# Weight packing in the projections: the rounding constant from two ScalarE activations in place of a VectorE operation

## The chip, the cores and the metric

The kernel runs on one Trainium2 chip, on all 8 cores, each with the same program on its own slice of the data: core 2b + h computes half h (512 of the 1024 rows) of batch b. There is no exchange between cores. The metric is the device time of the slowest core in microseconds, the median of several runs.

## The reference, cut to what matters

One transformer layer: cross-attention over 1601 context rows, then a gated feed-forward network whose weights and activations are rounded to FP4 in groups of 16.

```python
x = x + xattn(layernorm(x), ctx)          # 16 heads of 64, q from x, k and v from ctx
x = x + ffn(layernorm(x))

def fp4_quant_dequant(x):                 # groups of 16 along the last dimension
    scale = maximum(max(abs(xb)) / 6.0, 1e-12)
    xn = xb / scale
    idx = searchsorted([0.25, 0.75, 1.25, 1.75, 2.5, 3.5, 5.0], abs(xn))
    q = [0, 0.5, 1, 1.5, 2, 3, 4, 6][idx] * sign(xn) * scale
def ffn(x):
    h = silu(fp4_linear(x, w_gate)) * fp4_linear(x, w_up)
    return fp4_linear(h, w_down)
```

The rounding to the FP4 grid is done by adding and subtracting a constant that depends on the exponent of the normalised value: max(2^e, 1) times 1.5 x 2^22. The addition pushes the bits that the grid does not have out of the mantissa, and the subtraction leaves the rounded value. This study is about how the constant for the weights is made.

## The kernel before, in words

The program has four stages: `project` (L248), `attend` (L722), `project_out` (L1163) and `ffn` (L1390). Each stage is a block of five engine programs, and a stage begins when all engines have ended the one before. The change is in `project`.

**What `project` does.** It computes k, v and q for the core and stores them in DRAM, split into a high and a low float32r part, three products each (high x high, high x low, low x high). The output is cut into blocks, listed in `outs` (L259 to L264): 32 K blocks (0 to 31: two halves of the features, four column ranges of 448, 384, 384 and 386, four row groups), 26 V blocks (32 to 57), 8 Q blocks (58, 59, 60 and, further on, five more). A block is 12 matmuls. Between the Q blocks stand short "max" units: score products of the first two heads, of which only the maximum is kept (the first four, 61 to 64, stand behind block 60 and ahead of the fourth Q block, 65).

**Order of the engines, block for block.** TensorE fills one of six PSUM banks (OB, L319) and goes on when the block six before has been evicted (L515). ScalarE runs over the blocks (L576): it waits for the product and for the store that last used one of the four staging tiles (L580), and evicts the high half (L586 for V, L588 for K and Q). VectorE then subtracts the high half from the bank and gets the low half (L688, L690), and SP stores the block. Some blocks carry extra work, listed in `beside` (L272 to L279): splitting the next weight half into high and low (on ScalarE L562, on VectorE L605; the low half frees the buffer, and SP then loads the next 1 MB of weights, L353, on the same queue as the stores), the layer norm of x at block 36, and four transposes of x behind blocks 49, 51, 53 and 55 (TensorE L534, high half ScalarE L599, low half VectorE L701). TensorE has one bank for the transposes, so the second turn waits for the low half of the first (L532).

**Packing.** Beside this, 19 pieces of the feed-forward weights are packed: 11 of 1024 columns (gate and up) and 8 of 704 (down). POOL loads a piece (three slots). VectorE runs seven steps on it (`quant`, L632): 0 the largest absolute value of each group (L642), 1 the scale (L644), 2 its reciprocal (L646), 3 a shrink factor (L648), 4 the product with it (L650), 5 the bitwise AND that keeps the exponent (L655), 6 the maximum with 1 and the product with ROUND_AT (L657). POOL then adds and subtracts the constant (L465, L467) and writes the grid value as bfloat16. It loads the piece three further on behind that (L470). Step 5 waits until POOL has packed the piece two before (L654), as there are two tiles for the constant.

**Which block gets which step** is planned by hand-set costs: from block 6 to block 60, the spare VectorE units of each block are summed (7 for a K block, 9 for a V block, less 2 and less the cost of the extra work) and the list of all steps is cut in proportion:

```python
    DVE_WORK = {"ctx": 6, "w": 8, "norm": 18, "turn": 2}
        spare = (7 if outs[o][0] in (0, 1) else 9) - 2 - sum(DVE_WORK[what] for what, _ in beside[o]) - debt
    steps_at = [steps[len(steps) * share[o] // share[-1]:len(steps) * share[o + 1] // share[-1]] for o in range(NO)]
```

VectorE takes the steps of a block behind its subtraction and its extra work (L704).

**POOL's end of the stage.** Ahead of the last two pieces POOL waits until all others are packed and the product of block 57 is made (L457, L458), and clears the tiles of the first head (`clear`, L182 to L198); TensorE's first max unit needs them (L499). After the last piece it clears those of the second head.

Of the kernel before, what the change touches and what calls it, by code (L numbers as in the profile page):

```python
# [16 lines left out]
ALU = mybir.AluOpType  # L17
ACT = mybir.ActivationFunctionType
AX = mybir.AxisListType

P = 128
# [39 lines left out]
def make_identity(nc, pool, ident, step):  # L61

    nc.gpsimd.memset(ident[:], 0.0).then_inc(step, 1)
    pool.wait_ge(step, 1)
    nc.gpsimd.affine_select(out=ident[:], in_=ident[:], compare_op=ALU.not_equal, fill=1.0, base=0,
                            pattern=[[-1, P]], channel_multiplier=1).then_inc(step, 1)
# [181 lines left out]
def project(nc, x, ctx_t, wq, bq, wk, bk, wv, mask, gu, down, q_parts, k_parts, v_parts, packed, front, ident):  # L248
# [16 lines left out]
    NO = len(outs)  # L265
# [14 lines left out]


    PIECES = [("gu", i) for i in range(GU_TILES // 2)] + [("d", i) for i in range(2 * RT)]
    STEPS = 7
    A_RING, MAGIC_RING = 3, 2
    WIDE = 2 * DIM

# [15 lines left out]
    for o in range(NO):  # L302
# [2 lines left out]
        debt = max(0, -spare) if inside else 0  # L305
        share.append(share[-1] + (max(spare, 0) if inside else 0))
    steps_at = [steps[len(steps) * share[o] // share[-1]:len(steps) * share[o + 1] // share[-1]] for o in range(NO)]

    with ExitStack() as ctx:  # L309
        m = Memory(nc, ctx, "proj")  # L310
# [10 lines left out]
        stats = m.sb("stats", [P, XT, 6])  # L321
        mean_var = m.sb("mean_var", [P, XT, 2])
        settle = m.sb("settle", [P, 1])
        rstd = m.sb("rstd", [P, 5, XT])
        a = [m.sb(f"a{i}", [P, WIDE]) for i in range(A_RING)]
        magic = [m.sb(f"magic{i}", [P, WIDE]) for i in range(MAGIC_RING)]
# [14 lines left out]
        turned, t_hi, t_lo = m.sem("turned"), m.sem("t_hi"), m.sem("t_lo")  # L341
        a_loaded = [m.sem(f"a_loaded{i}") for i in range(A_RING)]
        quant_step, snapped, packed_done = m.sem("quant_step"), m.sem("snapped"), m.sem("packed_done")
        block = ctx.enter_context(nc.Block())

        def ctx_cols(c):
# [89 lines left out]
        @block.gpsimd  # L436
        def _(pool):
            def load(i):
                kind, n = PIECES[i]
                cols, _, _ = piece(i)  # L440
                if kind == "gu":
                    src = gu[2 * n * P:2 * (n + 1) * P, :].rearrange("(t p) n -> p t n", p=P)
                    dst = a[i % A_RING][:].rearrange("p (t n) -> p t n", t=2)
                else:
                    t, half = divmod(n, 2)
                    src, dst = down[t * P:(t + 1) * P, half * cols:(half + 1) * cols], a[i % A_RING][:, 0:cols]
                pool.dma_start(dst, src).then_inc(a_loaded[i % A_RING], 16)

            for part in range(2):
                nc.gpsimd.memset(key[part][:, :, KEYS:].bitcast(F32), 0.0).then_inc(padded, 1)  # L450
            make_identity(nc, pool, ident, consts)
            pool.wait_ge(ctx_lo, DK)
            for i in range(A_RING):
                load(i)
            for i in range(len(PIECES)):
                if i == len(PIECES) - 2:
                    pool.wait_ge(packed_done, i)  # L457
                    pool.wait_ge(made, first_out[4])  # L458
                    front.clear(pool, 0, first)
                    pool.wait_ge(front.cleared, Front.CLEARS)  # L460
                cols, grid, _ = piece(i)
                slot, mag = a[i % A_RING][:, 0:cols], magic[i % MAGIC_RING][:, 0:cols]

                pool.wait_ge(quant_step, STEPS * (i + 1))
                nc.gpsimd.tensor_tensor(slot, slot, mag, ALU.add).then_inc(snapped, 1)  # L465
                pool.wait_ge(snapped, i + 1)
                nc.gpsimd.tensor_tensor(grid, slot, mag, ALU.subtract).then_inc(packed_done, 1)  # L467
                if i + A_RING < len(PIECES):
                    pool.wait_ge(packed_done, i + 1)
                    load(i + A_RING)  # L470
            pool.wait_ge(packed_done, len(PIECES))
            front.clear(pool, 1, front.head(1))
            pool.wait_ge(o_lo, outs.index(("turn_max", 0, 0)) + 1)
            front.place_max(pool, 0, first, front.nmax_rows[0], front.first_placed)
# [77 lines left out]
        def x_turned(t):  # L552
            return tbank[t % TB][:].rearrange("p (k n) -> p k n", k=DK)

        @block.scalar
        def _(act):
            def split_w(j):
                act.wait_ge(w_loaded, 16 * j)
                if j >= 2:

                    act.wait_ge(made, first_out[j - 1])
                nc.scalar.activation(w[j % 2][0][:], wraw[:], ACT.Copy).then_inc(w_hi, DK)  # L562

            def split_ctx(c):
                k0, n = ctx_cols(c)
                act.wait_ge(ctx_loaded[c % 2], 16 * ((c + 1) // 2))
                nc.scalar.activation(key[0][:, :, k0:k0 + n], raw[:, c % 2, :, 0:n], ACT.Copy).then_inc(ctx_hi, DK)

            for k in range(DK):
                act.wait_ge(first_w[k], 16)  # L570
                nc.scalar.activation(w[0][0][:, k, :], wraw[:, k, :], ACT.Copy).then_inc(w_hi, 1)
                act.wait_ge(first_ctx[k], 16)
                nc.scalar.activation(key[0][:, k, 0:KC[0][1]], raw[:, 0, k, :], ACT.Copy).then_inc(ctx_hi, 1)
            split_ctx(1)
            act.wait_ge(b_loaded, 32)
            for o in blocks:  # L576
                bank, hi, _ = stage_views(o)
                act.wait_ge(made, o + 1)
                if number[o] >= ST:
                    act.wait_ge(stored[number[o] % ST], 16 * (number[o] // ST))  # L580
                if number[o] == number[first_out[4]] + ST:

                    act.wait_ge(front.first_query, 16)
                    act.wait_ge(front.queried, 7 * 16)
                if HALVES[outs[o][0]][0] == "v":
                    nc.scalar.activation(hi, bank, ACT.Copy).then_inc(o_hi, 1)  # L586
                else:
                    nc.scalar.activation(hi, bank, ACT.Identity, bias=bias_of(o)).then_inc(o_hi, 1)  # L588
                for what, n in beside[o]:
                    if what == "ctx":  # L590
                        split_ctx(n)
                    elif what == "w":
                        split_w(n)
                    elif what == "norm":
                        act.wait_ge(root_in, 1)
                        nc.scalar.activation(rstd[:, 1, :], rstd[:, 0, :], ACT.Sqrt).then_inc(rooted, 1)
                    else:
                        act.wait_ge(turned, n + 1)
                        nc.scalar.activation(xt[0][:, :, n * P:(n + 1) * P], x_turned(n), ACT.Copy).then_inc(t_hi, 1)  # L599

        @block.vector
        def _(dve):
# [29 lines left out]
            def quant(i, k):  # L632

                cols, _, scale = piece(i)
                g, av, mag = cols // GROUP, a[i % A_RING][:, 0:cols], magic[i % MAGIC_RING][:, 0:cols]
                blocks = av.rearrange("p (g w) -> p g w", w=GROUP)
                if k == 0:
                    dve.wait_ge(a_loaded[i % A_RING], 16 * (i // A_RING + 1))
                if i or k:
                    dve.wait_ge(quant_step, STEPS * i + k)  # L640
                if k == 0:
                    ins = nc.vector.tensor_reduce(peak[:, 0, 0:g], blocks, AX.X, ALU.max, apply_absolute_value=True)  # L642
                elif k == 1:
                    ins = nc.vector.tensor_scalar(scale, peak[:, 0, 0:g], 1.0 / FP4_MAX, SCALE_MIN, ALU.mult, ALU.max)  # L644
                elif k == 2:
                    ins = nc.vector.reciprocal(peak[:, 1, 0:g], scale)  # L646
                elif k == 3:
                    ins = nc.vector.tensor_scalar(peak[:, 2, 0:g], peak[:, 1, 0:g], SHRINK, None, ALU.mult)  # L648
                elif k == 4:
                    ins = nc.vector.tensor_tensor(blocks, blocks,  # L650
                                                  peak[:, 2, 0:g].unsqueeze(2).to_broadcast([P, g, GROUP]), ALU.mult)
                elif k == 5:
                    if i >= MAGIC_RING:
                        dve.wait_ge(packed_done, i - MAGIC_RING + 1)  # L654
                    ins = nc.vector.tensor_scalar(mag.bitcast(I32), av.bitcast(I32), 0x7F800000, None, ALU.bitwise_and)  # L655
                else:
                    ins = nc.vector.tensor_scalar(mag, mag, 1.0, ROUND_AT, ALU.max, ALU.mult)  # L657
                ins.then_inc(quant_step, 1)

            for k in range(DK):  # L660
# [1024 lines left out]
```

## Time and profile before

| | us |
|---|---|
| median of 3 runs (lowest to highest) | 691.66 (691.17 to 692.2) |
| profiled execution | 692.63 |
| its span on the slowest core, core 2 | 690.8 |
| spans of the 8 cores | 683.7 to 690.8 |
| projections in the span | 0 to 211 |
| attention begins on TensorE at | 215.7 |
| mean granted TensorE clock of the cores | 0.965 to 0.973 |

How to read it: the span is the time from the first to the last instruction of one core; the execution's own time has some 1.8 us around it. Engines are PE (TensorE), PEld (its weight loads), DVE (VectorE), ACT (ScalarE), POOL (GpSimd) and SP (SyncE, which here issues DMAs). The granted clock is given as a share of full speed. In a row of the timeline the bracket tells how long the engine stood idle ahead of the instruction and which instruction of which engine ended that.

### The profile page before, as it was taken

The numbers are of one execution on the slowest core, as the hardware profiler recorded it, in microseconds if no ns is written. First come the engines' busy times: TensorE is split into PE (matmuls) and PEld (weight loads), VectorE is DVE, ScalarE is ACT, GpSimd is POOL, SyncE is SP. The second block draws the span as 40 slices with busy tenths as digits, with TensorE's granted clock in tenths as the row PEclk, the third lists the DMA queues.
The fourth block names the chain that finished last, engine by engine and source line by source line (L and its number), as shares of the span: only waits on it lengthen the run. The fifth ranks groups of instructions, "written<-read, shape, count | busy, mean of one in ns | idle before, by whom it ended". The sixth has DMA issues, their size and how long they took to land. (4 is left out here: it accounts for less than half of the span.)

```text
span 690.8 us, 9738 instructions; the slowest of 8 cores (683.7 to 690.8 us)
## 1 busy us (share of the span) xinstructions
PE 630.7 (91%) x3151; PEld 521.0 (75%) x3151; DVE 548.8 (79%) x1007; ACT 348.2 (50%) x636; POOL 450.9 (65%) x394
## 2 busy tenths in 40 slices
PE   4989899879886999999999999999998975899997
PEld 4889788667764777777777777777767864799996
DVE  3399599998865988888888899888746889867675
ACT  4343223232314877777778788777875241222221
POOL 2028486585945987787777787777855565865752
PEclk9999999999998999999999999999998997999999
DMA  7979868679898956566666655654212000000001
GB/s 165 327 255 234 306 223 281 229 237 322 225 250 219 217 126 137 129 131 151 152 152 152 140 124 131 135 131 103 66 58 77 1 0 1 0 1 1 2 1 61
DMA packets 63461, 97.62 MB, mean 141 GB/s; under 512 B 6065, under 2 KB 43058, under 8 KB 63410
## 3 DMA queue, kind: packets, MB, share of 16 engines
q1 hardware_dynamic: 61122, 88.34, 47.8%
q0 software_dynamic: 2288, 8.66, 4.4%
q8 instruction: 25, 0.41, 0.3%
q14 instruction: 26, 0.21, 0.1%
HBM read 63.87 MB, written 32.00 MB: 139 GB/s over the span
## 5 line engine op out<-in xcount | busy, mean ns | idle before, releaser
L846 POOL TENSOR_TENSOR att_acc<-att_acc,att_p_hi 128x512 f32<-128x512 f32 x157 | 202.2, 1288 | 36.6 <-ACT att_p_hi L988 17.8
L988 ACT ACTIVATE att_p_hi<-att_s_bank 128x512 fp32r<-128x512 f32 x208 | 124.9, 601 | 63.0 <-PE att_s_bank L906 57.7
L1021 DVE TENSOR_TENSOR att_p_lo<-att_s_bank,att_p_hi 128x512 fp32r<-128x512 f32 x208 | 140.0, 673 | 13.2 <-ACT att_s_bank L990 12.2
L990 ACT ACTIVATE att_s_bank<-att_s_bank 128x512 f32<-128x512 f32 x208 | 124.8, 600 | 0.0
L240 DVE TENSOR_REDUCE front_pmax<-att_c_bank 128x1 f32<-128x512 f32 x175 | 117.4, 671 | 5.7 <-PE att_c_bank L230 5.7
L465 POOL TENSOR_TENSOR proj_a<-proj_a,proj_magic 128x1024 f32<-128x1024 f32 (+1 forms) x19 | 40.0, 2103 | 67.3 <-DVE proj_magic L657 67.1
L525 PE MATMUL proj_obank<-proj_w_hi,front_arena 128*128 128x512 f32 x208 | 69.0, 409 | 2.1 <-DVE front_stage L688 2.1
L525 PE MATMUL proj_obank<-front_arena,proj_w_hi 128*128 128x384 f32 (+2 forms) x224 | 60.9, 354 | 6.9 <-DVE front_stage L690 6.9
L905 PE MATMUL att_s_bank<-front_arena 128*128 128x512 f32 x143 | 60.2, 421 | 6.2 <-PEq L309 5.9
L906 PE MATMUL att_s_bank<-front_arena 128*128 128x512 f32 x143 | 57.2, 400 | 0.0
L916 PE MATMUL att_o_bank<-att_p_hi,front_arena 128*128 128x512 f32 x143 | 56.8, 398 | 0.0
L926 PE MATMUL att_l_bank<-att_p_lo,front_arena 128*66 128x512 f32 x143 | 54.7, 394 | 0.0
L230 PE MATMUL att_c_bank<-front_arena 128*128 128x512 f32 x115 | 47.1, 411 | 3.5 <-DVE front_nmax_rows L1035 3.3
L525 PEld LDWEIGHTS proj_obank<-proj_w_hi,front_arena 128*128 128x128 f32 x208 | 40.6, 195 | 12.4 <-DVE front_stage L688 2.6
L525 PEld LDWEIGHTS proj_obank<-front_arena,proj_w_hi 128*128 128x128 f32 x224 | 42.8, 198 | 8.4 <-DVE front_arena L611 4.0
L525 PE MATMUL proj_obank<-proj_w_lo,front_arena 128*128 128x512 f32 x104 | 42.3, 407 | 0.0
L588 ACT ACTIVATE front_stage<-proj_obank,proj_bk 128x384 fp32r<-128x384 f32 (+2 forms) x32 | 18.8, 594 | 46.2 <-DMA dram_k_parts<-front_stage 41.1
L525 PE MATMUL proj_obank<-front_arena,proj_w_lo 128*128 128x384 f32 (+2 forms) x112 | 39.3, 351 | 0.0
L905 PEld LDWEIGHTS att_s_bank<-front_arena 128*128 128x128 f32 x143 | 27.4, 192 | 15.7 <-issue 7.3
L586 ACT ACTIVATE front_stage<-proj_obank 128x512 fp32r<-128x512 f32 x26 | 15.1, 597 | 47.6 <-DMA dram_v_parts<-front_stage 30.9
L1471 POOL TENSOR_TENSOR kept_hidden<-kept_hidden,ffn_magic 128x384 f32<-128x384 f32 (+1 forms) x16 | 15.0, 940 | 34.6 <-DVE ffn_magic L1603 34.6
L230 PEld LDWEIGHTS att_c_bank<-front_arena 128*128 128x128 f32 x115 | 22.1, 192 | 18.2 <-DVE front_nmax_rows L1035 7.6
(234 smaller groups left out, 1607.3 us busy)
## 6 DMA issues: line engine op xcount, KB each, us to landing
dram_v_parts<-front_stage SPq DMA_DIRECT2D x26, 512.0 KB, 4.2
front_arena<-dram_k_parts SPq DMA_DIRECT2D x33, 400.5 KB, 6.6
front_arena<-dram_v_parts SPq DMA_DIRECT2D x11, 832.0 KB, 9.4
dram_k_parts<-front_stage SPq DMA_DIRECT2D x16, 384.0 KB, 4.2
proj_a<-in_w_gate_up POOLq DMA_DIRECT2D x11, 512.0 KB, 6.6
front_arena<-dram_q_parts SPq DMA_DIRECT2D x36, 128.0 KB, 7.3
att_val<-dram_v_parts SPq DMA_DIRECT2D x5, 832.0 KB, 8.9
dram_q_parts<-front_stage SPq DMA_DIRECT2D x8, 512.0 KB, 10.4
```

Of the source, the lines that this page charges most:

```text
L230: return nc.tensor.matmul(bank[:], tiles.query_c[:, qt * P:(qt + 1) * P], tiles.key_b[:, c * self.WIDE:(c + 1) * self.WIDE], start=True, s ...
L240: return self.nc.vector.tensor_reduce(self.pmax[h % 2][:, qt, c:c + 1], bank[:], AX.X, ALU.max)
L465: nc.gpsimd.tensor_tensor(slot, slot, mag, ALU.add).then_inc(snapped, 1)
L525: last = nc.tensor.matmul(bank[:, 0:n], lhs, rhs, start=(k == 0 and s == v == 0), stop=(k == DK - 1 and s == 1))
L846: nc.gpsimd.tensor_tensor(acc[h % 2][:], acc[h % 2][:], p_hi[e % HI_RING][:].bitcast(F32), ALU.add).then_inc(summed, 1)
L905: nc.tensor.matmul(bank[:], tiles.key_a[:, keys], tiles.query_a[:], start=True, stop=False)
L906: nc.tensor.matmul(bank[:], tiles.key_b[:, keys], tiles.query_b[:], start=False, stop=True).then_inc(scored, 1)
L916: nc.tensor.matmul(o_bank[h % O_RING][:], heads[h % HEAD_RING].val[:, t, 0:2 * DH], p_hi[e % HI_RING][:], start=(t == 0), stop=(t == KT - ...
L926: nc.tensor.matmul(l_bank[0:ROW, :], heads[h % HEAD_RING].val[:, t, DH:DH + ROW], p_lo[e % LO_RING][:], start=(t == 0), stop=(t == KT - 1) ...
L988: nc.scalar.activation(p_hi[e % HI_RING][:], s_bank[e % S_RING][:], ACT.Exp, scale=DH ** -0.5).then_inc(hi_made, 1)
L990: nc.scalar.activation(s_bank[e % S_RING][:], s_bank[e % S_RING][:], ACT.Exp, scale=DH ** -0.5).then_inc(exped, 1)
L1021: nc.vector.tensor_tensor(p_lo[e % LO_RING][:], s_bank[e % S_RING][:], p_hi[e % HI_RING][:].bitcast(F32), ALU.subtract).then_inc(lo_made, 1)
```

## The change

Step 6 goes from VectorE, so that a piece has six steps. ScalarE makes the constant from the exponent in place: Relu(ROUND_AT * x - ROUND_AT), then an addition of ROUND_AT, which together are max(x, 1) * ROUND_AT. Each piece's two activations stand in ScalarE's program behind the eviction and the extra work of the next block after the one that has the piece's step 5. POOL waits for them in place of step 6. POOL writes two columns with the constants at its start.

```diff
-    STEPS = 7
+    STEPS = 6
...
+    magic_at = [[] for _ in range(NO)]
+    for o in range(NO):
+        magic_at[min(b for b in blocks + [NO] if b > o) % NO] += [i for i, k in steps_at[o] if k == STEPS - 1]
...
+        round_at = m.sb("round_at", [P, 2])
...
+        magic_step, magic_made = m.sem("magic_step"), m.sem("magic_made")
...
+            nc.gpsimd.memset(round_at[:, 0:1], ROUND_AT).then_inc(magic_step, 1)
+            nc.gpsimd.memset(round_at[:, 1:2], -ROUND_AT).then_inc(magic_step, 1)
...
-                pool.wait_ge(quant_step, STEPS * (i + 1))
+                pool.wait_ge(magic_made, i + 1)
...
+                for i in magic_at[o]:
+                    mag = magic[i % MAGIC_RING][:, 0:piece(i)[0]]
+                    act.wait_ge(magic_step, i + 2)
+                    act.wait_ge(quant_step, STEPS * (i + 1))
+                    nc.scalar.activation(mag, mag, ACT.Relu, scale=ROUND_AT, bias=round_at[:, 1:2]).then_inc(magic_step, 1)
+                    act.wait_ge(magic_step, i + 3)
+                    nc.scalar.activation(mag, mag, ACT.Identity, bias=round_at[:, 0:1]).then_inc(magic_made, 1)
...
-                elif k == 5:
+                else:
                     if i >= MAGIC_RING:
                         dve.wait_ge(packed_done, i - MAGIC_RING + 1)
                     ins = nc.vector.tensor_scalar(mag.bitcast(I32), av.bitcast(I32), 0x7F800000, None, ALU.bitwise_and)
-                else:
-                    ins = nc.vector.tensor_scalar(mag, mag, 1.0, ROUND_AT, ALU.max, ALU.mult)
```

## Rows read from the trace of the kernel before

**Rows 1.** Page, part 1: busy us, share of the span and instructions of each engine.

```profile
PE 630.7 (91%) x3151; PEld 521.0 (75%) x3151; DVE 548.8 (79%) x1007; ACT 348.2 (50%) x636; POOL 450.9 (65%) x394
```

**Rows 2.** Busy time by window: length, PE, PEld, DVE, ACT, POOL (instructions), clock, DMA, GB/s.

```profile
95.00:120.00 25.00, 25.00 (x109) 20.09 (x108) 24.51 (x33) 7.03 (x9) 18.00 (x11) 1.00 0.77 260
120.00:130.00 10.00, 7.87 (x28) 5.93 (x27) 9.28 (x24) 3.59 (x8) 1.80 (x2) 0.83 0.66 254
147.00:160.00 13.00, 9.18 (x36) 7.07 (x35) 12.62 (x22) 2.77 (x5) 9.43 (x7) 0.87 0.83 290
```

**Rows 3.** Timeline of PE: start, us, line, count and, in brackets, idle before.

```profile
29.97 0.59 PE L525 MATMUL proj_obank<-front_arena,proj_w_hi 128*128 128x384 f32 x2 [0.83 <-DVE front_stage L690]
...
81.30 1.01 PE L525 MATMUL proj_obank<-front_arena,proj_w_hi 128*128 128x386 f32 x2 [3.43 <-DVE front_stage L690]
...
124.50 0.50 PE L525 MATMUL proj_obank<-proj_w_hi,front_arena 128*128 128x512 f32 x1 [2.13 <-DVE front_stage L688]
...
155.75 0.63 PE L534 MATMUL proj_tbank<-kept_ident,proj_raw 128*128 128x128 f32 x4 [3.82 <-DVE proj_xt_lo L701]
...
189.78 1.99 PE L230 MATMUL proj_obank<-front_arena 128*128 128x512 f32 x3 [2.02 <-DVE front_pmax L240]
```

**Rows 4.** Timeline of DVE: a weight split, blocks 37 and 38, the first turned block.

```profile
107.47 3.76 DVE L605 TENSOR_TENSOR proj_w_lo<-proj_wraw,proj_w_hi 128x2048 fp32r<-128x2048 f32 x1
...
123.76 1.28 DVE L688 TENSOR_TENSOR front_stage<-proj_obank,front_stage 128x512 fp32r<-128x512 f32 x2
...
154.93 0.68 DVE L701 TENSOR_TENSOR proj_xt_lo<-proj_tbank,proj_xt_hi 128x512 fp32r<-128x512 f32 x1
```

**Rows 5.** Timeline of DVE: steps 2 to 6 of piece 0, step 0 of piece 1.

```profile
43.47 0.56 DVE L646 RECIPROCAL proj_peak<-kept_gu_scale 128x64 f32<-128x64 f32 x1
43.94 0.54 DVE L690 SCALAR_TENSOR_TENSOR front_stage<-proj_obank,proj_bk,front_stage 128x384 fp32r<-128x384 f32 x1
44.40 0.22 DVE L648 TENSOR_SCALAR proj_peak<-proj_peak 128x64 f32<-128x64 f32 x1
44.65 1.22 DVE L650 TENSOR_TENSOR proj_a<-proj_a,proj_peak 128x1024 f32<-128x1024 f32 x1
...
46.32 0.68 DVE L655 TENSOR_SCALAR proj_magic<-proj_a 128x1024 int32<-128x1024 int32 x1
47.03 0.69 DVE L657 TENSOR_SCALAR proj_magic<-proj_magic 128x1024 f32<-128x1024 f32 x1
47.83 1.23 DVE L642 TENSOR_REDUCE proj_peak<-proj_a 128x64 f32<-128x1024 f32 x1
```

**Rows 6.** The tile of the constant: ns min/median/max, first and last start.

```profile
L657 DVE TENSOR_SCALAR proj_magic<-proj_magic x19: 514/681/930, 47.0 to 188.6; 128x1024 f32<-128x1024 f32 x11, 128x704 f32<-128x704 f32 x8
```

**Rows 7.** ACT groups by form, 0 to 215 us: busy us, mean ns, idle before.

```profile
L586 ACT ACTIVATE front_stage<-proj_obank 128x512 fp32r<-128x512 f32 x26 | 15.1, 597 | 47.6 <-DMA dram_v_parts<-front_stage 30.9 <-PE proj_obank L525 11.8 <-DMA dram_k_parts<-front_stage 4.8
L562 ACT ACTIVATE proj_w_hi<-proj_wraw 128x2048 fp32r<-128x2048 f32 x5 | 9.5, 1908 | 0.0
...
L588 ACT ACTIVATE front_stage<-proj_obank,proj_bq 128x512 fp32r<-128x512 f32 x8 | 5.5, 689 | 27.0 <-PE proj_obank L525 19.4 <-DMA dram_q_parts<-front_stage 7.6
...
L567 ACT ACTIVATE front_arena<-proj_raw 128x1536 fp32r<-128x1536 f32 x2 | 3.0, 1486 | 7.8 <-DMA proj_raw<-in_ctx_t 7.8
...
L596 ACT ACT_TABLE_LOAD x1 | 1.3, 1283 | 0.0
```

**Rows 8.** Timeline of ACT: the evictions of blocks 11 and 22, four behind the root.

```profile
48.82 0.58 ACT L588 ACTIVATE front_stage<-proj_obank,proj_bk 128x384 fp32r<-128x384 f32 x1 [5.75 <-DMA dram_k_parts<-front_stage]
...
80.01 0.58 ACT L588 ACTIVATE front_stage<-proj_obank,proj_bk 128x384 fp32r<-128x384 f32 x1 [7.01 <-DMA dram_k_parts<-front_stage]
...
120.73 2.07 ACT L586 ACTIVATE front_stage<-proj_obank 128x512 fp32r<-128x512 f32 x4
```

**Rows 9.** Timeline of POOL: the first clearing begins; piece 17 after it.

```profile
176.15 0.15 POOL L182 MEMSET front_arena<- 128x62 f32 x1
...
182.69 1.71 POOL L465 TENSOR_TENSOR proj_a<-proj_a,proj_magic 128x704 f32<-128x704 f32 x1
```

## The prediction

> **What bounds the kernel now.** I read the busy shares first. TensorE is busy for 91% of the span [rows 1], so only its idle time and its slow-clock time can be won back, and a shorter VectorE program matters only where TensorE waits for it. The edit touches only the projections, the first 211 us, so I went to the stretches of that stage. From 95 to 120 us TensorE is never idle and VectorE is busy for 24.51 of 25 us, while ScalarE has 7.03. From 120 to 130 and from 147 to 160 VectorE is still full, but TensorE has 7.87 of 10 and 9.18 of 13 at a granted clock of 0.83 and 0.87 [rows 2]. The reader should see two engines of nearly equal load, with TensorE ahead by up to the six banks it may fill.
>
> The TensorE timeline shows where the six banks ran out [rows 3]. It stood still 3.43 us before 81.30 and 2.13 us before 124.50, for an eviction of VectorE each time; 3.82 us before 155.75, for the low half of the first turned block of x; 2.02 us before 189.78, for a maximum. VectorE's own order says why [rows 4]: the low half of block 37 starts only at 123.76, behind the layer norm, and that of the turned block at 154.93. At 81.30 VectorE itself waited: ScalarE's eviction of block 22 came at 80.01, after 7.01 us of waiting for a store [rows 8]. So VectorE's lag is the price of the stalls at 124.50 and 155.75, and only indirectly of the one at 81.30 (its weight split starts a 1 MB load, which the store queues behind).
>
> **What is removed.** One VectorE operation for each of 19 pieces, median 681 ns and least 514 [rows 6]; with the gap to the next start (47.03 to 47.83) a 1024-column piece gives back about 0.77 us [rows 5], a 704-column one some 0.6. 14.6 us become 0 on VectorE, but only what lies ahead of a stall counts.
>
> **What is added.** Two ScalarE activations a piece, from SBUF to SBUF with a bias column. No row has that shape. Copy takes 597 ns at 512 columns and 1908 at 2048, which is 0.854 ns a column, and a bias column adds 689 - 597 = 92 [rows 7]: 1.13 us at 1024 columns, 0.85 at 704. The bounds of one are the neighbours at 512 and 1536 columns, 0.60 and 1.49. A pair with 0.1 us of hand-over is then 2.35 us (1.3 to 3.1), or 1.8. Together they are 40 us of ScalarE time. It is idle for over six tenths of each stretch [rows 2], so as work they cost nothing; what they can cost is order. ScalarE takes them behind the eviction of the block after the one with the piece's last VectorE step (the bitwise AND), and the next eviction queues behind both. VectorE needs that eviction.
>
> So I count for each piece. From the end of the AND, ScalarE needs 2.35 + 0.58 = 2.95 us to the next eviction. VectorE meanwhile has the steps left in the AND's block, its own subtraction (0.53, in the V blocks 0.62) and the steps that the new spreading puts beside it, at 1.23, 0.25, 0.58, 0.25, 1.22 and 0.70 us for steps 0 to 5 (starts to starts, step 1 priced as step 3, of the same shape) [rows 4, 5]. The rest is a new wait. I re-ran the spreading formula with six steps to see which block gets which step.
>
> Blocks 8 to 18 (42 to 66 us): three operations go, 2.3 us. New waits: eviction 11 was already held until 48.82 by a store [rows 8], so its pair starts at 49.4 and eviction 12 ends at 52.3, where VectorE is ready at 50.8: 1.5. Then 0.36 for piece 1, 0.3 ahead of the weight split (ScalarE's half now follows a later eviction) and 0.6 behind it. Sum: 0.5 later. It reaches TensorE at 81.30 through the load that the split releases. Bounds: 1.5 later, 1.0 earlier.
>
> Blocks 22 to 36 (81 to 117 us): five go, 3.85 us. Waits: pieces 4 to 8 give 0.36, 0.1, 0.94, 0.27 and 0.27 (piece 6, for one: AND last in its block, then 0.53 + 1.23 + 0.25 = 2.01, and 2.95 - 2.01 = 0.94), and 1.3 at the weight split of block 33, whose ScalarE half (1.91) now comes just in time [rows 7]. Sum: 0.6 earlier. VectorE's half of that split took 3.76 us beside POOL's packing [rows 4]; I leave it there. Bounds: 1.5 later, 2.0 earlier.
>
> Blocks 37 to 49 (124 to 155 us): five go, 2 x 0.77 + 3 x 0.6 = 3.34; step 0 of piece 14, which stood ahead of the turned block's low half, now stands behind it, 1.23 x 704/1024 = 0.85; one wait of 0.5 (piece 11), since elsewhere the AND is followed by a long step 0. Sum: 3.7 earlier. Bounds: 2.0 and 4.2.
>
> At 124.50 this gives 0.1 us: that stall stays. At 155.75 it gives 0.1 + 3.7 = 3.8, and TensorE was ready at 151.93: that stall goes. Behind it TensorE ran 13 us at 0.87, 1.7 us lost [rows 2]. A stall of 0.83 us at 29.97 was followed by matmuls at their full pace [rows 3], which speaks for all of the 1.7; but 0.8 us of error in the sums brings the dip back, so I take half, 0.85 (ends 0 and 1.7).
>
> The tail. POOL waits for the pair of piece 16 before it packs it, and only then clears the first head's tiles, 176.15 to 182.69 [rows 9]. In the new order the pair ends 0.6 + 1.8 us behind the product of block 56, packing takes 2 x 1.71 and the clearing 6.5: 12.4 us, where TensorE reaches the first maximum in four blocks of 12 matmuls at 25.00/109 = 0.23 us [rows 2], some 11. It will stall there for 1.3 to 1.7 us, a wait that is new. In exchange VectorE comes to that maximum earlier and most of the 2.02 us before 189.78 goes: I book 0 (ends -1.7 and +2.0). POOL's weight loads are issued later by a pair, against three slots ahead: nothing, unless a piece's step 0 has to wait for one. Piece 18's pair stands behind the fourth query block, where ScalarE is otherwise idle; POOL's second clearing then ends about 1.2 us later (a pair of 1.8 for an operation of 0.6); its first user stands behind the 13 units of the first head and their joined maximum, and if that cover is gone TensorE waits those 1.2. Two one-column memsets at POOL's start lie in its idle time: nothing. SP's queue is not passed by anything.
>
> Sum: -0.5 + 0.6 + 3.7 + 0.85 + 0 = 4.6 us earlier. The stage ends in a barrier of all engines, and what follows is unchanged, so it is kept. The profiled execution took 692.63 us (span 690.8 and 1.8 around it) and would take 688.0; it stands 0.97 above the median of the three runs, 691.66, which becomes 687.1.
>
> **The rivals.** Slower, by hand-over: the pair is longer than I think, and each wait with it. The 13 hand-overs ahead of 155.75 remove 10.3 us (the moved step 0 included) and add 6.5; 0.3 us more on each, a pair of 2.65 instead of 2.35, and nothing is left. At the upper bound, 3.1, each is 0.75 longer: the three stretches give -2.7, -3.2 and 0, VectorE is 5.9 us later, and TensorE waits all of it at 81.30, 124.50 and 155.75: 697.5 us. For it: no activation from SBUF to SBUF with a bias column is in the profile, and VectorE has no slack there [rows 2]. Against: the rows fix a line through 512 and 2048 columns [rows 7]. The Trainium skill speaks for this side: "ScalarE: Activation LUTs", section "Rules for kernel authors", puts relu, max and add on VectorE, not on ScalarE. By that rule the edit is a loss for every piece (0.68 us become 2.35), and the time would be that of this rival; the rows bear it out for a single operation and not for a full VectorE beside an idle ScalarE.
>
> No change: the evictions follow stores and loads, not VectorE. The V blocks' evictions on ScalarE spent 30.9 us waiting for stores [rows 7], and if those come no earlier, the late 3.7 us go into that wait, or into POOL's loads: 691.7, within 1.2. For it: 7.01 us before 80.01 [rows 8]. Against: a store starts when VectorE has finished the block, so it moves with VectorE.
>
> Much faster: ScalarE runs ahead as it does now (four evictions in a row at 120.73 [rows 8]) and the waits don't appear. Then 3.85 us come before 117 and the stall at 124.50 goes with its dip: 2.13 + 1.7 + 3.82 + 1.7 = 9.35 us, 682.3. Against: an eviction stands behind each pair in ScalarE's order.
>
> Not what it says: Relu needs another table. A load takes 1283 ns [rows 7]; two a piece add 2.6 us to 13 hand-overs, 33 us, over 720. Against: copies ran straight on behind the square root [rows 8], so cheap functions share its table.
>
> **How the numbers follow.** Forecast, 1.4 to 7 us earlier: 0.50. Much faster: 0.11. No change: 0.17. Slower by hand-over: 0.20. Tables: 0.02. About 0.2% (1.4 us) is what a measurement of this kernel can tell from no change. So faster 0.50 + 0.11 = 0.61, within 0.17, slower 0.20 + 0.02 = 0.22. The likeliest case alone reaches from 684.5 to 690.2, by the bounds of its terms. The range goes from 682.5, which leaves out half of the much faster case (0.05), to 695.0, which leaves out the upper half of the slow one and the tables (0.13): 0.18 outside.
>
> **What would show it.** Right: no stall, or under 1 us, where the second turn of x begins; a stall of about 2 us still at the layer norm; pairs of 2.2 to 2.4 us; VectorE idle for some 0.3 to 1 us behind ScalarE's evictions after the pieces 0, 6 and 7; a new TensorE wait of over 1 us at the first maximum, for POOL's clearing. Wrong: pairs over 2.65 us, table loads between them, VectorE waiting for ScalarE at most pieces in the V blocks, or the turned block's low half no earlier than now.

## The result, and the profile after

The changed kernel took 694.79 us, the median of 9 runs, against 691.23 us for the kernel before, run beside it: a ratio of 1.0054, 95% interval 1.0039 to 1.0069. By this ratio it is 3.7 us slower (3.6 between the medians), where 4.6 us faster was predicted. Its profiled execution took 694.79 us with a span of 693.0 us, on core 0.

Below, some kernels are also compared by the mean span of the undisturbed cores, which are all cores whose granted clock was over 0.96 in the runs, with twice its standard error, because some runs have a disturbed die (in all nine of the changed kernel one die stood under 0.96) and the slowest core alone is less steady; the ratios, and the medians given beside them, leave out the runs that such a die made clearly longer. By the mean span the changed kernel stands at 689.5 ± 0.8 us. Of the kernel before beside it, only the profiled execution lists its cores, 687.4 us in the mean, so by this measure the loss is nearer 2 us than 3.7.

First the ScalarE groups by form, 0 to 215 us, of the changed kernel (busy us, mean ns, idle before), which answer to [rows 7]:

```profile
L593 ACT ACTIVATE front_stage<-proj_obank 128x512 fp32r<-128x512 f32 x26 | 14.3, 587 | 8.5 <-DMA dram_v_parts<-front_stage 5.6 <-PE proj_obank L532 2.9
L613 ACT ACTIVATE proj_magic<-proj_magic,proj_round_at 128x1024 f32<-128x1024 f32 x11 | 12.7, 1151 | 0.4
L611 ACT ACTIVATE proj_magic<-proj_magic,proj_round_at 128x1024 f32<-128x1024 f32 x11 | 12.7, 1150 | 29.5 <-DVE proj_magic L669 29.4
...
L613 ACT ACTIVATE proj_magic<-proj_magic,proj_round_at 128x704 f32<-128x704 f32 x8 | 7.1, 885 | 0.3
L611 ACT ACTIVATE proj_magic<-proj_magic,proj_round_at 128x704 f32<-128x704 f32 x8 | 7.1, 884 | 11.9 <-DVE proj_magic L669 11.9
```

A pair is 1.150 + 1.151 = 2.30 us of work, or 1.77; from the start of the first to the end of the second it takes 2.33 or 1.80 us, the price that the prediction took. The line that nobody had edited is the one that moved. VectorE's groups of the AND (L655) and of the removed operation (L657) before, and then those of the AND and of step 0 after, in the same view:

```profile
L655 DVE TENSOR_SCALAR proj_magic<-proj_a 128x1024 int32<-128x1024 int32 x11 | 8.7, 787 | 0.2
L657 DVE TENSOR_SCALAR proj_magic<-proj_magic 128x1024 f32<-128x1024 f32 x11 | 8.1, 734 | 0.2
...
L655 DVE TENSOR_SCALAR proj_magic<-proj_a 128x704 int32<-128x704 int32 x8 | 5.3, 668 | 0.2
...
L657 DVE TENSOR_SCALAR proj_magic<-proj_magic 128x704 f32<-128x704 f32 x8 | 4.5, 561 | 0.2
```

```profile
L669 DVE TENSOR_SCALAR proj_magic<-proj_a 128x1024 int32<-128x1024 int32 x11 | 17.1, 1556 | 0.2
...
L669 DVE TENSOR_SCALAR proj_magic<-proj_a 128x704 int32<-128x704 int32 x8 | 9.7, 1210 | 0.2
...
L656 DVE TENSOR_REDUCE proj_peak<-proj_a 128x44 f32<-128x704 f32 x8 | 7.1, 888 | 3.3 <-DMA proj_a<-in_w_down 3.1
```

26.8 us in place of 14.0: the 12.6 us of the removed operation (8.1 + 4.5) came back as 12.8 us of AND, and VectorE is as busy as before (549.2 us against 548.8, [rows 1]). The last row holds a second surprise: step 0 waited 3.1 us in sum for POOL's loads, which it never did before.

Why the same instruction takes 0.7 us or 2.8 us is seen by laying two timelines beside each other, VectorE's ANDs and then POOL's packing (start, us):

```profile
87.91 2.55 DVE L669 TENSOR_SCALAR proj_magic<-proj_a 128x1024 int32<-128x1024 int32 x1
...
93.93 1.21 DVE L664 TENSOR_TENSOR proj_a<-proj_a,proj_peak 128x1024 f32<-128x1024 f32 x1
95.17 0.77 DVE L669 TENSOR_SCALAR proj_magic<-proj_a 128x1024 int32<-128x1024 int32 x1
...
101.91 2.80 DVE L669 TENSOR_SCALAR proj_magic<-proj_a 128x1024 int32<-128x1024 int32 x1
```

```profile
87.50 2.41 POOL L474 TENSOR_TENSOR kept_gu_grid<-proj_a,proj_magic 128x1024 bf16<-128x1024 f32 x1
...
92.98 2.41 POOL L472 TENSOR_TENSOR proj_a<-proj_a,proj_magic 128x1024 f32<-128x1024 f32 x1 [2.05 <-ACT proj_magic L613]
95.47 2.75 POOL L474 TENSOR_TENSOR kept_gu_grid<-proj_a,proj_magic 128x1024 bf16<-128x1024 f32 x1
...
101.77 2.39 POOL L474 TENSOR_TENSOR kept_gu_grid<-proj_a,proj_magic 128x1024 bf16<-128x1024 f32 x1
```

POOL's subtraction ends at 87.50 + 2.41 = 89.91, and the AND that began beside it at 87.91 + 2.55 = 90.46, 0.55 later. The addition ends at 95.39, the AND at 95.94: again 0.55. So it goes for all 15 of the 19 ANDs that begin while POOL packs: they end 0.54 to 0.59 us (1024 columns) or 0.38 to 0.40 (704) after POOL's instruction, however early they began. The four others take 0.68, 0.70, 0.53 and 0.52. So I read the AND as held until POOL's instruction is done.

The Trainium skill has this rule on its page "SBUF — State Buffer", section "Who interferes with whom": VectorE and GpSimd share one pair of SBUF ports; a tensor_scalar may run in a mode that uses it, and then whichever of the two issued first keeps the pair for its whole instruction while the other stands still. The trace agrees, by the constant 0.55 (0.39 at 704 columns) behind POOL's end. It also shows the other order: the subtraction of 95.47 began inside an AND and took 2.75 us in place of 2.40.

Behind the change stands one delay. POOL now starts on a piece a pair later (idle until L613 in the rows above), and its 4.9 us of packing, which began beside step 0 of the next piece, now reach that piece's AND. TensorE's stalls, in its timeline (idle before, in brackets), which answer to [rows 3]:

```profile
125.96 0.80 PE L532 MATMUL proj_obank<-proj_w_hi,front_arena 128*128 128x512 f32 x1 [4.56 <-DVE front_stage L700]
...
156.86 0.63 PE L541 MATMUL proj_tbank<-kept_ident,proj_raw 128*128 128x128 f32 x4 [2.31 <-DVE proj_xt_lo L713]
164.85 0.63 PE L541 MATMUL proj_tbank<-kept_ident,proj_raw 128*128 128x128 f32 x4 [1.76 <-DVE proj_xt_lo L713]
...
187.41 1.17 PE L230 MATMUL proj_obank<-front_arena 128*128 128x512 f32 x4 [2.04 <-POOL front_arena L198]
```

At the layer norm it stands 4.56 us where it was 2.13; the stall of 3.82 at the turned block became 2.31 and 1.76; the wait for POOL's clearing is new. Against these, the stall of 3.43 us ahead of 81.30 became two of 0.79 and 1.32. By stretches (length, PE, PEld, DVE, ACT, POOL, granted clock, DMA, GB/s), to be read against [rows 2]:

```profile
120.00:130.00 10.00, 5.44 (x16) 3.99 (x16) 9.27 (x24) 2.97 (x6) 2.58 (x2) 0.76 0.74 287
...
147.00:160.00 13.00, 10.69 (x51) 8.45 (x50) 11.80 (x19) 5.03 (x8) 9.31 (x7) 1.00 0.59 203
```

The first of these lost work, 5.44 us in 10 where it was 7.87, and its granted clock fell from 0.83 to 0.76; in the second the clock rose from 0.87 to 1.00, the higher of its two levels throughout.

The delay at the layer norm does not last. By the mean of the eight cores' traces, one execution of each kernel, VectorE ends its half of block 37 1.6 us later than before the change, that of block 45 0.2 us earlier, and that of block 46 2.9 us later; attention begins 2.4 us later. Between blocks 45 and 46 stands a step 0 that waits for its load (2.13 us on core 0, 1.8 to 3.1 on the eight cores). In these traces, then, the held ANDs take back what the removal gave, and what is lost beyond that comes in at the late load.

### The profile page after: what moved, and what is told of

Same layout as the page of the kernel before. It is cut to its first block and busy times, and to the rows that moved or that the text cites. A ratio compares the mean times of both kernels' runs of the same rounds, so it can differ in the third digit from the quotient of the medians.

```text
span 693.0 us, 9778 instructions; the slowest of 8 cores (685.5 to 693.0 us)
## 1 busy us (share of the span) xinstructions
PE 629.2 (91%) x3151; PEld 517.0 (75%) x3151; DVE 549.2 (79%) x988; ACT 383.4 (55%) x674; POOL 452.3 (65%) x396
## 5 line engine op out<-in xcount | busy, mean ns | idle before, releaser
L472 POOL TENSOR_TENSOR proj_a<-proj_a,proj_magic 128x1024 f32<-128x1024 f32 (+1 forms) x19 | 42.8, 2252 | 71.4 <-ACT proj_magic L613 71.3
L532 PEld LDWEIGHTS proj_obank<-proj_w_hi,front_arena 128*128 128x128 f32 x208 | 40.4, 194 | 17.2 <-DVE front_stage L700 6.0
L611 ACT ACTIVATE proj_magic<-proj_magic,proj_round_at 128x1024 f32<-128x1024 f32 (+1 forms) x19 | 19.7, 1038 | 41.4 <-DVE proj_magic L669 41.3
L854 POOL TENSOR_TENSOR att_acc<-att_p_hi 128x512 f32<-128x512 f32 x16 | 20.7, 1294 | 21.2 <-issue 21.0
```

The lines of the kernel that those rows point to most:

```text
L532: last = nc.tensor.matmul(bank[:, 0:n], lhs, rhs, start=(k == 0 and s == v == 0), stop=(k == DK - 1 and s == 1))
```

## The experiments

The edits are shown shortened: only the lines that decide, without casts, the setting up of tiles, and most semaphores.

The theory: the ANDs are **held by POOL**, because it packs later. Its rivals: **hand-over**, evictions that queue behind pairs, and **late loads**, POOL's weights that come after step 0 wants them.

**The AND with a column operand.** If a column took the AND out of the mode that is held, it would run evenly.

```
-  tensor_scalar(mag, av, 0x7F800000, None, bitwise_and)
+  tensor_scalar(mag, av, mask_col[:, 0:1], None, bitwise_and)
```

> The changed kernel with one edit: the bitwise AND takes its mask from a column in SBUF and not from an immediate. Held by POOL (the theory): in the changed kernel the AND takes 0.7 us when POOL rests and up to 2.8 us when POOL's add or subtract of the piece before runs beside it; with a column operand it should run at one pace whatever POOL does, as VectorE's operation with two columns does at 128x512 (544 ns), so an estimated 1.1 to 1.2 us at 1024 columns and 0.8 at 704, no single one over 1.5, in sum about 19 us in place of 26.8, and the kernel should be 2 to 4 us faster than the changed one (691 to 693). Hand-over (rival): the AND's length is not what counts, since ScalarE's pair of 2.35 us follows it anyhow; a slower uncontended AND then makes no gain, 694 to 696. Late loads (rival): the waits of step 0 for POOL's loads stay at about 3 us, 694 to 695.

Measured: ratio 1.0049 to the kernel before (1.0004 to 1.0094), 690.3 ± 0.6 us by the undisturbed cores against 686.2 ± 0.4, no gain, and the edit did not do what it was meant to: the ANDs sum to 17.2 + 9.7 us, free ones take 0.74 us, held ones up to 2.80. A column does not free the AND; the run tells the theories apart in nothing.

**A ring of four pieces.**

```
-  A_RING, MAGIC_RING = 3, 2
+  A_RING, MAGIC_RING = 4, 2
```

> The changed kernel with a ring of four weight pieces in place of three, so that each of POOL's loads starts one piece earlier. Late loads (rival): the waits of VectorE's step 0 for a load (0.93 us ahead of 141.47, 2.13 us ahead of 147.96 in the changed kernel) go, and the kernel is 1 to 3 us faster than the changed one, 692 to 694. Held by POOL (the theory): the waits go too, but VectorE's AND stays at some 27 us in sum and the layer norm as late as it is; the gain is under 1.5 us. Hand-over (rival): no gain, 694 to 695.

Measured: 1.0029 (0.9991 to 1.0067). No wait for a load is left, the ANDs stay at 27 us. The gain over the changed kernel, 0.0025 or 1.7 us, is no larger than the uncertainty of the two ratios. The run with the column operand, whose ANDs and late loads are those of the changed kernel (26.9 us, and 3.0 us of waits) and which ran on the same chip, gives a closer comparison: by the undisturbed cores 688.6 ± 0.6 us with the ring of four against 690.3 ± 0.6, so late loads cost 1.7 ± 0.8 us. The kernel stays 2.4 us behind the 686.2 ± 0.4 of the kernel before with all loads in time: late loads are part of the loss, and not all of it.

**POOL late, ScalarE untouched.** In the kernel before:

```
-  pool.wait_ge(quant_step, STEPS * (i + 1))
+  pool.wait_ge(quant_step, STEPS * (i + 1) + (2 if i + 1 < len(PIECES) else 0))
```

> The kernel before with one edit: POOL packs each piece but the last only when VectorE is two steps into the next piece, some 1.5 to 2 us later, about as late as the pair of activations makes it; ScalarE has no work added, and VectorE does its seven steps. Held by POOL (the theory): POOL's add and subtract now fall on the next piece's AND and on step 6 behind it; the 128x1024 ANDs, 0.79 us each before, rise to a mean of 1.2 or more, the two kinds together by 6 us or more, and the kernel is 2 to 5 us slower than before (693 to 696). Hand-over (rival): nothing queues on ScalarE, so the time is that of before within 1 us. Late loads (rival): loads come about 2 us later, at most 1 to 2 us of waits at step 0, and the ANDs keep their 0.79 us.

Measured: 704.16 us at the lowest; mean span of the undisturbed cores 698.7 ± 0.8 us against 686.2 ± 0.4, 12.5 us slower. VectorE's groups in this kernel:

```profile
L655 DVE TENSOR_SCALAR proj_magic<-proj_a 128x1024 int32<-128x1024 int32 x11 | 14.4, 1311 | 0.2
L657 DVE TENSOR_SCALAR proj_magic<-proj_magic 128x1024 f32<-128x1024 f32 x11 | 13.4, 1214 | 0.2
...
L655 DVE TENSOR_SCALAR proj_magic<-proj_a 128x704 int32<-128x704 int32 x8 | 11.1, 1394 | 0.2
...
L657 DVE TENSOR_SCALAR proj_magic<-proj_magic 128x704 f32<-128x704 f32 x8 | 7.7, 960 | 0.2
```

Both tensor_scalars are held: 46.6 us in place of 26.6 (14.0 + 12.6). Nothing queues on ScalarE and no step 0 waits for a load, so packing that comes some 2 us late costs this without any pair. The loss was twice and more what the theory had said: the two kinds together rose by 20 us, where it had put 6 or more.

**The pair alone, on a scratch tile.** In the kernel before, VectorE and POOL as they were:

```
+  for i in pair_at[o]:
+      act.wait_ge(quant_step, STEPS * i + 6)
...
+      activation(scr, scr, ACT.Relu, bias=round_at[:, 1:2])
+      activation(scr, scr, ACT.Identity, bias=round_at[:, 0:1])
```

> The kernel before with the pair of activations added as dummy work: ScalarE does Relu and then Identity on a scratch tile of the piece's size, behind the AND and in the same place in its order as in the changed kernel, while VectorE keeps its seventh step and POOL packs as early as before. Nothing that the kernel computes depends on the pair. Hand-over (rival): evictions queue behind the pairs and VectorE, with all its work kept, waits for them; 3 to 6 us slower than before, 695 to 698, with VectorE's waits for ScalarE between 40 and 200 us up by some 8 us. Held by POOL (the theory): the ANDs stay at 0.79 us and the loss is under 2 us (under 693.5), since by the sums of the prediction a pair costs VectorE some 0.5 us per piece at most and no operation of VectorE's is removed here to pay for it.

Measured: 1.0049 (1.0018 to 1.0079), 3.4 us; by the undisturbed cores 687.7 ± 0.6 against 686.2 ± 0.4, 1.5 us. The ANDs are held no more than before (7.8 + 5.4 us). So hand-over has a price of its own, and the rival is not empty: some 1.5 to 3.4 us, with nothing removed from VectorE to pay for it.

**Packing left out, in both kernels.** POOL's two operations take 16 columns of each piece, so nearly all of the packed weights stay zero; this separates the change from POOL's work.

```
-  tensor_tensor(slot, slot, mag, ALU.add)
+  tensor_tensor(slot[:, 0:16], slot[:, 0:16], mag[:, 0:16], ALU.add)
```

> The changed kernel with nearly all of POOL's packing left out: its add and subtract take 16 columns of each piece (both grids are zeroed at POOL's start). All else is there. Held by POOL (the theory): ANDs of 0.69 and 0.53 us throughout, about 12 us in sum in place of 26.8, the layer norm some 5 us earlier on VectorE, and now the sum of the prediction should come out: 3 to 6 us faster than the kernel before without packing. Hand-over (rival): the evictions still queue behind the pairs, so it stays 1 to 4 us slower than the kernel before without packing. Late loads: these go as well, since POOL has nothing to do ahead of them; by that theory the two kernels without packing differ by 0 to 1 us.

> The kernel before with the same packing left out as in the changed kernel without packing: the control for it. Few of its ANDs met POOL's work, so all theories give the time of before or 0 to 2 us less (689.5 to 691.5); the theory of holding gives the ANDs 0.68 and 0.52 us, 11.7 us in sum in place of 14.0.

Measured, on one chip: 686.60 us with the change (0.9903 of the kernel before, 0.9874 to 0.9932) and 689.65 without (0.9944, 0.9913 to 0.9976); by the undisturbed cores 679.9 ± 1.0 against 683.2 ± 0.8. **Without packing the change makes the kernel 3.3 ± 1.2 us faster by the cores (3.0 by the medians); with it, on another chip, it was 3.7 us slower by the ratio.** The ANDs of the changed kernel without packing:

```profile
L673 DVE TENSOR_SCALAR proj_magic<-proj_a 128x1024 int32<-128x1024 int32 x11 | 7.6, 688 | 0.2
...
L673 DVE TENSOR_SCALAR proj_magic<-proj_a 128x704 int32<-128x704 int32 x8 | 4.5, 557 | 0.2
```

12.1 us, against 26.8 with packing. This edit also empties POOL ahead of its loads and its clearing, so not all of the some 7 us between the two signs is the AND's.

**The AND as an operation of two tensors.**

```
-  tensor_scalar(mag, av, 0x7F800000, None, bitwise_and)
+  tensor_tensor(mag, av, mask_col[:, 0:1].to_broadcast([P, cols]), bitwise_and)
```

> The changed kernel with one edit: the AND is an operation of two tensors, its second input a mask column spread over the piece, like step 4 of each piece, which kept its 1.21 us at 1024 columns beside POOL's add and subtract in the changed kernel. Held by POOL (the theory): if the form is what is held, each AND takes some 1.2 us (1024 columns) or 0.9 us (704) whatever POOL does, 20.5 us in sum in place of 26.8, and the kernel is 1 to 3 us faster than the changed one (692 to 694). By the rule of the Trainium skill in SBUF — State Buffer, section Who interferes with whom, an operation with two inputs in SBUF also contends with GpSimd: then the ANDs are held as before, over 27 us in sum, and the time is that of the changed kernel or worse, 694 to 697. Hand-over (rival): no gain in either case.

Measured: 1.0140 (1.0115 to 1.0165), ANDs of 1.22 us when free and up to 3.32 beside POOL, 34.6 us in sum. My expectation fell: this form is held too, and a held AND of 1024 columns ends some 1.08 us behind POOL's instruction. The same section of the Trainium skill ("SBUF — State Buffer", "Who interferes with whom") says that a VectorE instruction with two inputs in SBUF contends with a GpSimd instruction that reads SBUF; this run agrees, by that 1.08. It also says that a tensor_scalar can enter a mode with two ports and a tensor_tensor has none; 1.22 us for 0.68 on the free AND fits that. And 7.8 us more of AND (34.6 - 26.8) gave some 6 us more in time: here VectorE's time does reach the end.

**Packing moved behind the next AND.**

```
-  A_RING, MAGIC_RING = 3, 2
+  A_RING, MAGIC_RING = 4, 2
...
   pool.wait_ge(magic_made, i + 1)
+  if i < 16:
+      pool.wait_ge(quant_step, STEPS * (i + 2))
```

> The changed kernel with two edits: POOL packs a piece (but the last three) only after the AND of the next piece, so that its work lies beside steps 0 to 4 and not beside an AND, and the ring of weight pieces has four slots, so that the later packing makes no load late. Held by POOL (the theory): the 1024-column ANDs take 0.7 us, the sum falls from 26.8 to under 15 us, and the kernel is 3 to 6 us faster than the changed one, 688.5 to 692, level with the kernel before or ahead of it. Hand-over (rival): the pairs are where they were, so no more than the ring alone gives, 693.5 to 695.

Measured: 0.9986 (0.9964 to 1.0009), level with the kernel before; by the undisturbed cores 685.4 ± 0.6 against 687.6 ± 0.5, 2.2 us faster. All arithmetic and all pairs of the changed kernel are there; only the time at which POOL works and the ring are others. Its ANDs, and the end of the layer norm's stall in TensorE's timeline:

```profile
L671 DVE TENSOR_SCALAR proj_magic<-proj_a 128x1024 int32<-128x1024 int32 x11 | 7.6, 689 | 1.0 <-POOL kept_gu_grid L476 0.9
...
L671 DVE TENSOR_SCALAR proj_magic<-proj_a 128x704 int32<-128x704 int32 x8 | 5.7, 710 | 2.3 <-POOL kept_gu_grid L476 2.1
```

```profile
126.30 0.50 PE L534 MATMUL proj_obank<-proj_w_hi,front_arena 128*128 128x512 f32 x1 [1.13 <-DVE front_stage L702]
```

13.3 us of AND, and 1.13 us of stall where it was 4.56. The price is new waits of VectorE ahead of the AND, 0.9 + 2.1 us, until POOL has freed the tile. The control, the kernel before with a ring of four:

> The kernel before with a ring of four weight pieces and nothing else: the control for the moved packing, which came with such a ring. The kernel before never waited for a piece's load, so all theories expect the time of before within 0.7 us, and its ANDs at 14 us in sum; if it is 2 us faster than before, the ring and not the moved packing made the gain.

Measured: 1.0029 (0.9996 to 1.0062). The kernel before gains nothing from the ring. The changed kernel gained 1.7 ± 0.8 us from it; the step from the ring alone (2.4 us slower than before) to the moved packing (2.2 faster), 4.6 us, is the moved packing's, as far as two chips can be compared.

**The pair taken apart**, on top of the moved packing: Identity goes behind the next eviction.

```
+  snap_at[min(b for b in blocks if b > o) if i < 16 else o].append(i)
```

> The changed kernel with POOL's packing moved behind the next AND and four ring slots (as in the run before this one), and the pair taken apart: Relu stands where the pair stood, Identity behind the eviction after it (but for the last three pieces), so that an eviction has 1.15 us ahead of it and not 2.3. Hand-over: if queueing behind pairs still costs what the dummy pair cost in the kernel before (some 1.5 to 3 us), half of that comes back: 1 to 2 us faster than with the packing moved alone. Held by POOL: the ANDs are free already (12.9 us in sum), so no further gain, within 0.7 us of that kernel; VectorE's total wait for ScalarE may fall, but behind stores that hold the evictions anyhow.

Measured: 686.39 us, 0.9926 (0.9882 to 0.9971); by the undisturbed cores 680.9 ± 0.6 against 685.8 ± 0.4, 4.9 us faster than the kernel before, where the moved packing alone had 2.2 on another chip. This is the version that beats both. ScalarE's timeline there shows an eviction between the two activations:

```profile
89.12 1.15 ACT L623 ACTIVATE proj_magic<-proj_magic,proj_round_at 128x1024 f32<-128x1024 f32 x1 [2.23 <-DVE proj_magic L683]
90.18 0.56 ACT L601 ACTIVATE front_stage<-proj_obank,proj_bk 128x386 fp32r<-128x386 f32 x1
90.64 1.14 ACT L618 ACTIVATE proj_magic<-proj_magic,proj_round_at 128x1024 f32<-128x1024 f32 x1
91.68 0.57 ACT L601 ACTIVATE front_stage<-proj_obank,proj_bk 128x386 fp32r<-128x386 f32 x1
```

**POOL's clearing one piece earlier**, alone on the moved packing and with the pair taken apart:

```
-  if i == len(PIECES) - 2:
+  if i == len(PIECES) - 3:
```

> The changed kernel with POOL's packing moved and four ring slots, and POOL's clearing of the first head's tiles one piece earlier, ahead of the packing of piece 16. The tail of the prediction (POOL's clearing now ends last at the first maximum): TensorE's wait of 2.0 to 2.2 us for the clearing goes; if that wait sets the end of the stage, the kernel is 1 to 2 us faster than with the packing moved alone. Rival: the 2.4 us wait for the joined maximum behind it grows by as much, since VectorE's ANDs of pieces 17 and 18 then meet the later packing; no gain, within 0.7 us.

> All of the edits together: packing moved, four ring slots, Identity taken apart from Relu, the clearing one piece earlier. If hand-over and the clearing each still cost, it is 2 to 4 us faster than with the packing moved alone (some 688 to 690) and clearly faster than the kernel before; if only the holding cost, it is level with it (691 to 692.5).

Measured: 0.9990 (0.9949 to 1.0031) and 0.9961 (0.9921 to 1.0001); by the undisturbed cores 1.4 and 3.7 us faster than before, each about 1 us less than without this edit. TensorE's waits, 25 to 240 us (us in total, times, longest), in the first of the two:

```profile
PE proj_obank L230 <- DVE front_pmax L240: 3.0, 1, 3.0
...
PE proj_obank L514 <- DVE front_nmax L245: 0.4, 1, 0.4
```

No wait for the clearing is left, and one of 3.0 us for the first maximum stands in its place: no gain, as the rival had said, though the wait that grew is not that for the joined maximum (0.4). The wait for the clearing does not set the end. The second version was expected 2 to 4 us ahead of the moved packing alone; by the cores it is 1.5 ahead (3.7 against 2.2).

## Why the prediction was wrong

**The step that failed** is the price of the AND: 0.70 us "starts to starts", read from a time at which POOL did not pack, and used for a time at which it does. With it the prediction booked the whole removed operation as given back, 0.77 us a piece of 1024 columns, while the ANDs took 0.67 us more each (12.8/19). Its own sign of being wrong came: the turned block's low half began at 156.04, where it was 154.93. The row that warned was in its hands: the weight split of 3.76 us beside POOL's packing [rows 4] was seen, and left as it was, as an oddity of one place. The AND itself was stretched in the kernel before, to 1.00 us or more in four of its 19 instances, each beside POOL's subtraction; the longest, in VectorE's timeline and then POOL's:

```profile
138.55 1.50 DVE L655 TENSOR_SCALAR proj_magic<-proj_a 128x704 int32<-128x704 int32 x1
```

```profile
137.26 2.41 POOL L467 TENSOR_TENSOR kept_gu_grid<-proj_a,proj_magic 128x1024 bf16<-128x1024 f32 x1
```

The delay of POOL by a pair was named, but only its loads and the clearing were followed from it, not what its packing would lie beside. No rival had this: "slower, by hand-over" had the sign, but its condition, a pair of 2.65 us or more, was not met (2.33). That 694.79 us lies within the range is luck: its upper end stood for such pairs.

**Three further terms.** "POOL's weight loads: nothing, unless a step 0 has to wait for one": two did, 0.93 and 2.13 us (a third 0.29), and the ring of four, which took these waits away, was worth 1.7 ± 0.8 us. At 155.75 the stall was to go; 2.31 and 1.76 us stayed, and of the 3.7 us nothing was left. The clock's dip behind it, booked at half, did go in that stretch (1.00), a gain that the stalls outweighed. At 124.50 it was to give 0.1; the stall grew by 2.4 (4.56 for 2.13), part of it by the layer norm's own tensor_scalar, 0.93 us in place of 0.17 and also beside POOL's subtraction. The 14.6 us of removed work is 19 times 0.77; by the prediction's own two prices it is 13.3, and the operation took 12.6. The sum did not use it.

**What held.** The pair (2.35 and 1.8 predicted, 2.33 and 1.80 measured) and no table load. The new wait for POOL's clearing (1.3 to 1.7 predicted, 2.04 measured), off the path by the run that removed it. Hand-over as a real cost: 1.5 to 3.4 us by the dummy pair, and 2.7 given back (4.9 - 2.2) by taking the pair apart. And the sum itself where POOL is out of the way: 4.6 us predicted, 3.3 measured without packing.

**Open:** how the some 7 us between the two signs divide exactly. By the undisturbed cores, each run against the kernel before on its own chip, they come to 1.7 us for late loads (4.1 slower to 2.4 slower), 4.6 for the time of the packing (2.4 slower to 2.2 faster) and 1.1 for the rest of POOL's work (2.2 to 3.3 faster), each good to about 1 us. The moved packing also moves POOL's loads and its clearing, so the 4.6 is not the AND's alone; that the time of the packing is the largest part is shown.

## What to carry to other kernels

An edit that makes an engine start later moves all its work in time: list what that work will lie beside, and check for each pair whether the trace already shows one of the two stretched. A duration in a profile belongs to the neighbours that it had; when the maximum of a group is far above its median, find out what ran beside the longest one before pricing by the median. And work handed to an idle engine is best given in short pieces, with the urgent work between them.

## What the runs showed of the hardware that was not expected

A long operation of two tensors can hold POOL too: VectorE's weight split from 109.54 to 111.83 stretched a subtraction that began at 109.72 to 4.36 us, from 2.40.

Not every operation is held. Step 4, with two inputs in SBUF (the second spread over each group of 16), took 1.21 or 1.22 us in all 11 of its 1024-column instances, though nine began while POOL packed, as that of 93.93 above. The rule of the Trainium skill on two inputs ("SBUF — State Buffer", "Who interferes with whom"), which the AND of two tensors bore out, does not show there. The short tensor_scalars of 44 and 64 columns kept their 0.19 to 0.23 us beside POOL as well, while the one of 4 columns in the layer norm was held. No run here says why.
